# Node phases of a four-layer graph network: stores split in two, work moved between ScalarE and GpSimd, and reordered

## What was changed

It has five parts.

- Stores: x is written as soon as `xout` is there (event `xnew_`), the table as soon as `hout` is (`hnew`), with semaphores of their own, and each buffer is given back by its own store (`xkept`, `tkept`).
- The copies from `sums` into `gm` and from `aux` into `dens` in layers 0 and 2 are issued on GpSimd and no longer on ScalarE.
- In layers 0 and 1 ScalarE runs a Sqrt or a Gelu over one column of constants ahead of the wait for the next real one of that function.
- In layer 2 TensorE turns the rows of `hout` one step later.
- In layer 1 the two Relus run on GpSimd, and VectorE adds x behind the norm's last operation in place of ahead of the square root's result.

```diff
--- before.py
+++ after.py
@@ -1565,9 +1565,10 @@
             pH = ps("pH", [P, 1024])
         counted = sem("counted")
         xl = [sem("xl0"), sem("xl1")]
-        stored = [sem("stored0"), sem("stored1")]
+        xstored = [sem("xstored0"), sem("xstored1")]
+        tstored = [sem("tstored0"), sem("tstored1")]
         loaded, chain, biased = sem("loaded"), sem("chain"), sem("biased")
-        ev = {n: Event(sem(n)) for n in ("dens_", "gm_", "nodes", "pre", "act_", "xnew_", "ready", "hnew", "kept")}
+        ev = {n: Event(sem(n)) for n in ("dens_", "gm_", "nodes", "pre", "act_", "xnew_", "ready", "hnew", "xkept", "tkept")}
         for n in ("varied", "rooted"):
             ev[n] = Event(sem(n), 2 if layer == 0 else 1)
         ev["rden_"] = Event(sem("rden_"), 2)
@@ -1584,35 +1585,82 @@
                 if layer == 1:
                     sp.dma_start(row[:, 0, :], params["b"].to_broadcast([P, D])).then_inc(loaded, 16)
                     sp.dma_start(w[:], params["W"]).then_inc(loaded, 16)
-                ev["kept"].start(sp)
-                with sp.Fori(0, STEPS // 2) as half:
-                    i = half * 2
-                    for r in range(2):
-
-                        ev["hnew"].wait(sp, i + r)
-                        sp.dma_start(blocks_of(xnew, i + r), xout[:, r]).then_inc(stored[r], 16)
-                        sp.dma_start(blocks_of(table, i + r), hout[:, r]).then_inc(stored[r], 16)
-                        sp.wait_ge(stored[r], i * 16 + 32)
-                        sp.sem_inc(ev["kept"].sem, 1)
+                ev["xkept"].start(sp)
+                ev["tkept"].start(sp)
+
+                def turn(now, last):
+                    if now:
+                        it, r = now
+                        ev["xnew_"].wait(sp, it)
+                        sp.dma_start(blocks_of(xnew, it), xout[:, r]).then_inc(xstored[r], 16)
+                    if last:
+                        lt, lr = last
+                        ev["hnew"].wait(sp, lt)
+                        sp.dma_start(blocks_of(table, lt), hout[:, lr]).then_inc(tstored[lr], 16)
+                    if now:
+                        sp.wait_ge(xstored[r], (it - r) * 8 + 16)
+                        sp.sem_inc(ev["xkept"].sem, 1)
+                    if last:
+                        sp.wait_ge(tstored[lr], (lt - lr) * 8 + 16)
+                        sp.sem_inc(ev["tkept"].sem, 1)
+
+                in_pairs(nc, sp, turn)
                 if layer == 0:
                     sp.wait_ge(counted, 16)
 
             @block.gpsimd
             def _(pool):
-                if layer == 0:
+                def copy_sums(it):
+                    ev["nodes"].wait(pool, it - 1)
+                    pool.nop(nofuse=True)
+                    nc.gpsimd.tensor_copy(gm[:], sums[:, ds(it * BC, BC)]).then_inc(ev["gm_"].sem, 1)
+                    if layer == 0:
+                        nc.gpsimd.tensor_copy(dens[:], aux[0:68, ds(it * BC, BC)]).then_inc(ev["dens_"].sem, 1)
+
+                if layer != 1:
+                    ev["gm_"].start(pool)
+                    ev["dens_"].start(pool)
+                if layer == 2:
                     with pool.Fori(0, STEPS // 2) as half:
                         i = half * 2
                         for r in range(2):
                             ev["xnew_"].wait(pool, i + r - 2)
                             pool.nop(nofuse=True)
                             pool.dma_start(xin[:, r], blocks_of(xold, i + r)).then_inc(xl[r], 16)
+                            copy_sums(i + r)
+                elif layer == 0:
+                    with pool.Fori(0, STEPS // 2) as half:
+                        i = half * 2
+                        for r in range(2):
+                            ev["xnew_"].wait(pool, i + r - 2)
+                            pool.nop(nofuse=True)
+                            pool.dma_start(xin[:, r], blocks_of(xold, i + r)).then_inc(xl[r], 16)
+                            copy_sums(i + r)
                             pool.wait_ge(xl[r], i * 8 + 16)
                             pool.wait_ge(loaded, 32)
                             pool.nop(nofuse=True)
                             nc.gpsimd.tensor_tensor(xin[:, r], xin[:, r], row[:, 1, :].unsqueeze(1).to_broadcast([P, BATCH, D]), ALU.add)\
                                 .then_inc(biased, 1)
                 else:
-                    load_blocks(nc, pool, ((xold, xin, xl),), ev["xnew_"])
+                    ev["hnew"].start(pool)
+
+                    def turn(now, last):
+                        if now:
+                            it, r = now
+                            ev["xnew_"].wait(pool, it - 2)
+                            pool.nop(nofuse=True)
+                            pool.dma_start(xin[:, r], blocks_of(xold, it)).then_inc(xl[r], 16)
+                        if last:
+                            lt, lr = last
+                            ev["ready"].wait(pool, lt)
+                            ev["tkept"].wait(pool, lt - 2)
+                            pool.nop(nofuse=True)
+                            nc.gpsimd.tensor_scalar(hout[:, lr, :, 0:32], nrm[:, :, 0:32], 0.0, None, ALU.max)
+                            nc.gpsimd.tensor_scalar(hout[:, lr, :, 32:D].rearrange("p b (i u) -> p b i u", i=3),
+                                                    nrm[:, :, 32:D].rearrange("p b (u i) -> p b i u", i=3), 0.0, None, ALU.max)\
+                                .then_inc(ev["hnew"].sem, 1)
+
+                    in_pairs(nc, pool, turn)
 
             @block.tensor
             def _(pe):
@@ -1620,6 +1668,14 @@
                 ev["hturned"].start(pe)
                 if layer == 1:
                     pe.wait_ge(loaded, 32)
+
+                def turn_rows(lt, lr):
+                    ev["hnew"].wait(pe, lt)
+                    ev["hT_"].wait(pe, lt - 1)
+                    pe.nop(nofuse=True)
+                    for b in range(BATCH):
+                        ins = pe.transpose(pH[:, b * P:(b + 1) * P], hout[:, lr, b, :], identf[:])
+                    ins.then_inc(ev["hturned"].sem, 1)
 
                 def turn(now, last):
                     if now:
@@ -1639,22 +1695,22 @@
                             for b in range(BATCH):
                                 ins = pe.transpose(pden[:, 68 * b:68 * b + 68], dens[:, b * P:(b + 1) * P], identf[0:68, 0:68])
                         ins.then_inc(ev["nodes"].sem, 1)
-                    if last and layer == 2:
-                        lt, lr = last
-                        ev["hnew"].wait(pe, lt)
-                        ev["hT_"].wait(pe, lt - 1)
-                        pe.nop(nofuse=True)
-                        for b in range(BATCH):
-                            ins = pe.transpose(pH[:, b * P:(b + 1) * P], hout[:, lr, b, :], identf[:])
-                        ins.then_inc(ev["hturned"].sem, 1)
+                    if last and layer == 2 and not (isinstance(last[0], int) and last[0] == 0):
+                        turn_rows(last[0] - 1, 1 - last[1])
 
                 in_pairs(nc, pe, turn)
+                if layer == 2:
+                    turn_rows(STEPS - 1, (STEPS - 1) % 2)
 
             @block.scalar
             def _(act):
                 a = nc.scalar
-                for n in ("rooted", "dens_", "gm_", "act_", "hnew", "hT_"):
+                for n in ("rooted", "act_", "hT_"):
                     ev[n].start(act)
+                if layer != 1:
+                    ev["hnew"].start(act)
+                if layer == 1:
+                    ev["gm_"].start(act)
 
                 def keep_turned(it):
                     ev["hturned"].wait(act, it)
@@ -1665,38 +1721,35 @@
                     if now:
 
                         it, r = now
-                        ev["nodes"].wait(act, it - 1)
-                        act.nop(nofuse=True)
-                        a.activation(gm[:], sums[:, ds(it * BC, BC)], ACT.Gelu_apprx_tanh if layer == 1 else ACT.Copy)\
-                            .then_inc(ev["gm_"].sem, 1)
-                        if layer == 0:
-                            a.activation(dens[:], aux[0:68, ds(it * BC, BC)], ACT.Copy).then_inc(ev["dens_"].sem, 1)
+                        if layer == 1:
+                            ev["nodes"].wait(act, it - 1)
+                            act.nop(nofuse=True)
+                            a.activation(gm[:], sums[:, ds(it * BC, BC)], ACT.Gelu_apprx_tanh).then_inc(ev["gm_"].sem, 1)
                         if layer == 2 and not isinstance(it, int):
                             keep_turned(it - 2)
                     elif layer == 2:
                         keep_turned(STEPS - 2)
                     if last:
                         lt, lr = last
+                        if layer == 1:
+                            ev["rooted"].wait(act, lt - 1)
+                            a.activation(s[:, 41:42], epsc[:], ACT.Sqrt)
                         root_scalar(nc, act, ev, lt, 1, mv[:, 0], s1 if layer == 0 else s, epsc)
```

(25 more changed lines are left out.)

## The computation

```python
h = jnp.maximum(_layernorm(x, axis=-1), 0.0)
x = x + _L0_gnn_ref(h, ...)     # attention with 4 heads; its tail:
                                #   alpha = exp_v / (denom[dst] + 1e-09); agg = segment_sum(alpha * Wh_src, dst)
                                #   return layer_norm(gelu(agg, approximate=False), ln_scale, ln_bias)
h = jnp.maximum(_layernorm(x, axis=-1), 0.0)
x = x + _L1_gnn_ref(h, ...)     # agg = segment_sum(h[src] * edge_attr, dst); return gelu(gelu(agg) @ W.T + b)
h = jnp.maximum(_layernorm(x, axis=-1), 0.0)
x = x + _L2_gnn_ref(h, ...)     # tensor product of h[src] with edge harmonics, summed by dst
h = jnp.maximum(_layernorm(x, axis=-1), 0.0)
x = x + _L3_gnn_ref(h, ...)     # mean over edges, two linear maps, a norm over the nodes
```

## Baseline

| what | value |
|---|---|
| time, median of 3 runs | 9480.04 us (9475.78 to 9484.09) |
| the profiled execution: its own time, its span | 9482.44 us, 9480.8 us |
| busy over the whole span: PE, DVE, ACT, POOL | 55%, 58%, 26%, 69% |
| phase zero: first start of the first, and last start of the seventh block's write of n_xout (L1766), one write | 2504.1 and 2698.6 us, 347 ns |
| phase zero: VectorE's wait for the transposed denominators (n_rden behind n_pden) | 23.0 us in 12 times, longest 2.1 us |
| phase zero: GpSimd's add of the bias, 128x896 f32 (L1612), mean of 14 | 2070 ns |
| table loads on ScalarE (ACT_TABLE_LOAD), one | 1.28 us |
| phase one: ScalarE's two Relus of a step (L1695, L1696), medians | 389 and 1082 ns |

### One profiled run, no edit

The page is one execution under the profiler, slowest core; times in us unless marked ns, Lnnn a source line. Parts: engine busy times, 40 slices in busy tenths (PEclk is TensorE's granted clock), DMA queues, the critical chain, the costliest instruction groups (busy, mean ns, idle before and its releaser), DMA issues. The chain is left out here.

```text
span 9480.8 us, 147414 instructions
## 1 busy us (share of the span) xinstructions
PE 5219.2 (55%) x37721; PEld 4645.3 (49%) x38033; DVE 5507.4 (58%) x16969; ACT 2460.1 (26%) x8224; POOL 6533.9 (69%) x6790
## 2 busy tenths in 40 slices
PE   6677777777423333333336777777773333333334
PEld 5566666666323333333325777777772333333333
DVE  6899999999742222222247888888884222222223
ACT  2566666666520000000032333333331000000001
POOL 2677777777347777777726777777763777777774
PEclk6899999999755555555557888888885565565556
DMA  5222222222222222222232222222223222222223
GB/s 187 67 53 52 52 52 52 52 53 52 62 71 53 53 53 53 53 53 53 53 90 62 60 59 59 59 60 59 59 54 101 53 53 53 53 53 53 53 53 105
DMA packets 485154, 587.47 MB, mean 62 GB/s; under 512 B 234979, under 2 KB 363559, under 8 KB 485069
## 3 DMA queue, kind: packets, MB, share of 16 engines
q0 software_dynamic: 227104, 500.09, 20.7%
q1 hardware_dynamic: 257742, 86.41, 3.7%
q10 hardware_dynamic: 224, 0.10, 0.0%
HBM read 520.64 MB, written 65.45 MB: 62 GB/s over the span
## 5 line engine op out<-in xcount | busy, mean ns | idle before, releaser
L485 POOL DMA_INDIRECT s_rows<-table,s_slots x3328 | 3156.6, 948 | 1095.4 <-issue 1005.1
L1347 PE MATMUL s_pagg<-s_hot,s_rows 128*128 128x128 f32 x6656 | 1545.9, 426 | 2688.9 <-DMA s_rows<-table,s_slots 2688.9
L1347 PEld LDWEIGHTS s_pagg<-s_hot,s_rows 128*128 128x128 f32 x6656 | 1439.7, 328 | 2795.1 <-issue 2795.1
L485 POOL DMA_INDIRECT a_rows<-table,a_slots x1664 | 1644.6, 988 | 572.6 <-issue 487.4
L485 POOL DMA_INDIRECT p_rows<-table,p_slots x1664 | 1578.9, 949 | 553.8 <-issue 506.8
L1516 PE MATMUL p_pagg<-p_hot,p_prod 128*128 128x128 f32 (+1 forms) x9984 | 1451.1, 318 | 544.8 <-issue 490.2
L1331 DVE TENSOR_TENSOR sums<-sums,s_pagg 128x128 f32 x416 | 120.0, 288 | 2795.8 <-PE s_pagg L1347 2795.8
L1516 PEld LDWEIGHTS p_pagg<-p_hot,p_prod 128*128 128x128 f32 (+1 forms) x9984 | 1416.2, 221 | 579.7 <-issue 579.7
L1116 DVE TENSOR_REDUCE a_tmax<-a_pz 128x4 f32<-128x512 f32 x1664 | 1132.4, 684 | 16.4 <-PE a_pz L922 6.3
L922 PE MATMUL a_pz<-a_partsT,a_pick 96*128 96x128 bf16 x6656 | 663.0, 223 | 126.9 <-DVE a_tmax L1116 71.6
L1424 ACT ACTIVATE p_prod<-p_rows,p_fac 128x128 f32<-128x128 f32 x1664 | 508.8, 388 | 594.2 <-DMA p_rows<-table,p_slots 594.2
(11 more groups left out here) (261 smaller groups left out, 7371.2 us busy)
## 6 DMA issues: line engine op xcount, KB each, us to landing
s_rows<-table,s_slots POOLq DMA_INDIRECT x3328
a_rows<-table,a_slots POOLq DMA_INDIRECT x1664
p_rows<-table,p_slots POOLq DMA_INDIRECT x1664
x<-n_xout SPq DMA_DIRECT2D x42, 448.0 KB
table<-n_hout SPq DMA_DIRECT2D x42, 448.0 KB
t_eft<-in_ef POOLq DMA_DIRECT2D x14, 960.0 KB
shx<-t_fac SPq DMA_DIRECT2D x14, 960.0 KB, 5.6
p_fac<-shx SPq DMA_DIRECT2D x208, 64.0 KB
```

What stands on the lines that cost most here:

```text
L485: g.indirect_dma_start(rows[:, r, t, 0:width], None, table, bass.IndirectOffsetOnAxis(slots[:, r * G + t:r * G + t + 1], 0)).then_inc(land ...
L1347: ins = pe.matmul(pagg[:, q, 0:P], rows[:, r, t, :], hot[:, q, t, :], start=(t == 0), stop=(t == G - 1))
```

## Forecast, written ahead of the run

The prediction took rings of waits, with no engine full, to bound the node phases. Savings of 47, 60 and 30 us, together 137 us, gave 9,345 us, 8 times in 10 between 9,310 and 9,405.

## On the chip

The edit saved 0.94% of the run time.

| what | before | after |
|---|---|---|
| time, median of 4 runs each | 9477.91 us (9468.61 to 9484.09) | 9387.90 us (9371.93 to 9408.54) |
| ratio, with its 95% interval | 1 | 0.9906 (0.9894 to 0.9919) |
| the profiled execution: its own time, its span | 9482.44 us, 9480.8 us | 9408.54 us, 9406.9 us |

The change saves 90 us of 9,478, or 0.94%.

What follows compares the result with a forecast made beforehand.

Steps and rivals of the forecast that it cites:

- three terms: Node phases zero, one and two: predicted savings of 47, 60 and 30 us, together 137 us.
- 14.8 to 11.2 us a step expected: Phase zero: both waits go, VectorE then sets the pace at about 11.2 us, 13 x 3.6 = 47 us saved.
- the denominators waited for the copies on ScalarE: Phase zero: VectorE waits about 2 us a step for transposed denominators behind ScalarE's Relu and two copies.
- the second wait: Phase zero: VectorE waits about 2 us a step for the Gelu behind a table load, 25.1 us in 13 times.
- the load ahead of its input, so both waits go: Phase zero: copies move to GpSimd, the table load ahead of its input; two waits of about 2 us each go.
- 7.1 us expected: Phase one: matmuls run under VectorE's work, step about 7.1 us, 13 x 4.6 = 60 us saved.
- have room up to about twice: GpSimd: copies and Relus of 128x896 may take up to about twice its add's 2.07 us.
- the Relus stood in the ring: Phase one: n_xc waits 55.7 us for matmuls, in a ring through the Gelu and ScalarE's two Relus.
- 6.7 us expected: Phase two: x lands in time when sent as soon as written, step about 6.7 us, 13 x 2.3 = 30 us.
- The store's wait: Phase two: n_xout waits 43.4 us for the store queue, which sends x only with the table.
- The new end: Phase two: the square root, queued on ScalarE behind the copy of turned rows, ends last; step about 6.7 us.
- no engine was full: Node phases: a step is a ring of waits; VectorE is busy only 10.4, 6.4 and 5.3 us a step.

## Afterwards

### Why the prediction was right in its direction and its range, and short on three terms

The main cause of the 90 us is that the node phases' steps became shorter, by 114.7 us in sum over 13 steps each. A node phase follows the edge phase of each of the first three layers and is called zero, one or two; a step forms, norms and stores 896 nodes, and is timed from one write of the new x by VectorE to the next. The phases gave 41.6, 45.2 and 27.9 us, because in each a ring of waits through other engines was opened: in phase zero through ScalarE's Relu, copies and Gelu, in phase one through the matmuls, the Gelu and the Relus, in phase two through the store queue. With the two stores joined again alone the kernel took 9436.7 us against 9387.9: 48.8 us lost, 30.5 of them in phase two's steps; 16.9 more fell in phase zero, where an add of GpSimd now met an operation of VectorE. With the copies back on ScalarE alone the steps lost 23.1 us in phase zero and 23.2 in phase two. With the Relus back on ScalarE alone phase one's steps lost 11.1. These do not simply add up: phase two needs both the early store and the copy off ScalarE. And they do not cover all: with the copies back phase zero keeps 18.5 us of its gain, with the Relus back phase one keeps 34.1. What is left there are changes of order, the Gelu ahead of the second square root in phase zero and the add of x behind the norm in phase one. Neither of them, nor the later turn of the rows in phase two, was put back alone, so what they are worth is not shown directly.

- Phase zero, 14.8 to 11.2 us a step expected, 11.6 measured: VectorE does set the pace. The 0.4 us more are one small operation behind the norm (n_s, line 532), 0.17 us before and 0.56 to 0.61 beside GpSimd's copy of dens; with the copies back on ScalarE it takes 0.17 again. That the denominators waited for the copies on ScalarE is right: with the copies back that wait is back, 25.1 us. The reason given for the second wait, the one for the Gelu, failed: "the load ahead of its input, so both waits go". Without the tables fetched ahead alone the step is the same, 152.9 us for 13, and that wait stays away, as it does with the copies back on ScalarE. By the order of ScalarE's queue the Gelu came late because it stood behind the second square root; the change also puts it ahead of that, which was not put back alone, and the load's 1.28 us then lie in time that nobody waits for. The Trainium skill, "ScalarE: Activation LUTs", section "What ACT_TABLE_LOAD costs", counts about 2.66 us for a switch, of which 1.28 are the load and the rest a drain. Here the Gelu of 2596.11 us lasts 0.95, the load starts at 2597.07, and the next operation at 2598.37, so a switch costs 1.3 us, and the measurement decides.
- Phase one, 7.1 us expected, 8.3 measured, 15 us of the missing gain. The step that failed is that Relus of that size on GpSimd "have room up to about twice" the price of its add, as if only their duration counted. They take 0.76 + 2.21 us at the median, in that room; but GpSimd also issues the loads of x, in order, and these now stood behind the Relus and their wait for the norm: they left 8.5 us or more behind the write that freed their buffer, and 0.7 in the kernel before. With the loads issued ahead of the Relu alone, 2.8 us behind that write, the step fell to 7.0 us and the kernel to 9357.7. That the Relus stood in the ring is right: back on ScalarE the step is 9.1. But 9.1 is still well under the 11.7 before, and for these 34.1 us over 13 steps the prediction names no part of the change. Before, VectorE added x ahead of the norm's last operations and waited there 23.5 us for the Gelu; with the add behind them 1.0 us of that remains, also with the Relus back. Leaving out the tables fetched ahead does not change phase one's 13 steps (107.3 us against 107.5). The later add is therefore the likely cause.
- Phase two, 6.7 us expected, 6.9 measured. The store's wait was the right one, but the prediction names the early store alone, and the copy off ScalarE is needed as well: with it back 23.2 of the 27.9 us are lost. The new end was right, the square root behind the copy of the turned rows: VectorE waits 1.23 to 1.28 us for it in 11 of the steps. GpSimd's copy under VectorE's norm stretches it to 2.50 us, against 1.88 with the copies on ScalarE; the timeline of after (start us, duration us):

```profile
7110.40 2.50 DVE L1835 TENSOR_SCALAR n_nrm<-n_xout,n_s 128x128 f32<-128x128 f32 x7
7110.82 0.97 POOL L1616 COPY n_gm<-sums 128x896 f32 x1 [0.46 <-PE n_pT L1691]
```

And the timeline of the kernel with the copies back on ScalarE:

```profile
7091.02 1.88 DVE L1825 TENSOR_SCALAR n_nrm<-n_xout,n_s 128x128 f32<-128x128 f32 x7
```

- The time. The prediction took the steps' gain for the kernel's. The steps gave 114.7 us, the runs 90.0, and 97.3 when the same kernel was timed again (9476.3 to 9379.0). The difference lies in the edge phases, which the change does not touch. In the first profile of the changed kernel the node phases, from the last gather ahead of them to the first behind, are 120.0 us shorter and the four gather phases 55.0 longer than before; in the second profile it is 121.4 and 18.8. Most of the 18.8 is the tensor product's: its 1664 gathers, issued by GpSimd at a pace of one each 1.25 us, took 952 ns there where the kernel before took 944, and 2101 us from first to last against 2085. The 955 ns and 2109 us of the first profile come on top by the execution, whose gathers were slower also ahead of the first node phase, 947 ns. With either kind of work, copies or Relus, back on ScalarE, the tensor product's took 944 or 945. With the Relus back the kernel took 9364.5 us, less than with them on GpSimd, though its steps were 11 us longer. That the slower gathers go with both kinds of work on GpSimd is shown in five profiles against three; whether the work itself does it, or the longer program that GpSimd then runs, no run tells apart, and the mechanism is open. The first sum phase differed from execution to execution of one kernel by 15 us (2104.5 and 2089.7 us from first to last gather).

What was right: no engine was full, the rings were named by their last waits, and the predicted end of each step was what the rows show, but for phase one's load. The reasons were right for the denominators, the store and the Relus, not for the Gelu of phase zero and the larger part of phase one.

### What to carry to other kernels

Work moved to an idle engine is priced by three things, not one: its duration there, what stands behind it in that engine's queue (here a load, which then also waits for the new work's input: 16.7 us), and what the other engine does at the same moment. When a buffer is given back late, look for what its store was bundled with; joining the stores again cost the kernel more than any other part put back alone, 48.8 us, though 16.9 of them by an add that moved. And compare the untouched phases of two profiles before a saving by the steps is called a saving of the kernel.

### What the hardware showed that was not expected

- GpSimd's add of 128x896 under VectorE's operation with two SBUF inputs stretched the latter from 1.93 to 3.76 us, nearly the whole add; whether the two meet was set by when a load landed.
- On GpSimd the same 896 elements per partition cost 0.95 us as a copy and 0.76 + 2.21 us as a maximum with zero. ScalarE's Relus of the same blocks took 0.39 + 1.08.
- Gathers in a phase without any of the changed instructions took 944 or 945 ns in three profiles and 952 or 955 in five, in step with whether GpSimd ran both copies and Relus in the node phases.
